# Making the mean of the FFN weights' absolutes inside the ninth query tile of an attention and ternary-FFN kernel

**Profile.** One profiled execution on the slowest core, in us unless ns is written; L12 is line 12 of the kernel. 1 busy time (PEld: TensorE's weight loads), 2 busy tenths in 40 slices (PEclk: granted clock), 3 DMA queues, 4 the chain that ended last, 5 costly groups with the idle time before them and its releaser, 6 DMA issues.

```text
span 732.8 us, 17610 instructions
## 1 busy us (share of the span) xinstructions
PE 679.0 (93%) x5834; PEld 416.6 (57%) x5834; DVE 579.0 (79%) x1355; ACT 497.9 (68%) x1151; POOL 348.0 (47%) x568
## 2 busy tenths in 40 slices
PE   6959699999999999899999999999889999999994
PEld 3435466667667667666766766766434444444441
DVE  5778788788888888778888888887678888888863
ACT  4668567566666666487787787787756766667671
POOL 2156356556556556365465565564413343343431
PEclk9988999999999999899999999999999999999998
DMA  8977133533433433314425425424122323222231
GB/s 294 337 237 252 22 115 53 130 101 71 128 96 77 123 88 90 114 38 137 126 40 136 121 45 136 117 49 130 30 44 58 67 62 86 57 72 57 72 79 42
DMA packets 121332, 75.61 MB, mean 103 GB/s; under 512 B 103505, under 2 KB 106961, under 8 KB 121297
## 3 DMA queue, kind: packets, MB, share of 16 engines
q1 hardware_dynamic: 117968, 64.71, 34.0%
q0 software_dynamic: 3328, 10.49, 4.4%
HBM read 46.03 MB, written 4.19 MB: 69 GB/s over the span
## 4 chain that ended last, share of the span: by engine, by line
PE 30%; issue 19%; POOL 17%; ACT 13%; DVE 11%; DMA 4%; SPq 3%; POOLq 0%; ACTq 0%; DVEq 0%
PE bank L671 15%; PE bank L683 7%; POOL pr_all L1101 5%; POOL tA L1070 5%; POOL qrt L1073 4%; DMA tern<-in_wo 3%; ACT pr_all L892 3%; ACT win L861 2%; PE bank L592 2%; POOL cs_sb L1044 2%; DVE mx L1514 2%; DVE tB L1481 2%; DVE win L1488 2%; PE bank L666 2%; DVE x_all L1628 1%
## 5 line engine op out<-in xcount | busy, mean ns | idle before, releaser
L592 PE MATMUL bank<-vo,win 128*128 128x512 f16 x768 | 176.4, 379 | 0.4 <-DVE win L1488 0.4
L892 ACT ACTIVATE pr_all<-bank,nm,factors 128x96 f32<-128x96 f32 x256 | 106.9, 427 | 93.7 <-DVE nm L1517 93.7
L592 PEld LDWEIGHTS bank<-vo,win 128*128 128x128 f16 x768 | 73.2, 98 | 76.9 <-DVE win L1488 0.6
L671 PE MATMUL bank<-tern,xnT 128*128 128x512 bf16 x512 | 116.1, 380 | 0.0
L1070 POOL TENSOR_TENSOR tA<-tA,tB 128x256 f32<-128x256 f32 x64 | 49.6, 776 | 135.8 <-DVE tB L1481 135.8
L1488 DVE TENSOR_TENSOR win<-bank,win 128x512 f16<-128x512 f32 x64 | 44.2, 691 | 57.9 <-ACT win L861 57.9
L671 PEld LDWEIGHTS bank<-tern,xnT 128*128 128x128 bf16 x512 | 47.5, 98 | 60.1 <-issue 7.2
L1105 POOL TENSOR_TENSOR psplit<-pr_all,psplit 128x384 f16<-128x384 f32 x64 | 58.5, 914 | 48.3 <-ACT psplit L867 48.3
L540 PE MATMUL bank<-qcs,projw 128*128 128x128 f16 x768 | 75.7, 220 | 0.0
L1663 DVE SCALAR_TENSOR_TENSOR vo<-bank,small,vo 128x512 f32<-128x512 f32 x64 | 46.5, 748 | 27.0 <-ACT vo L955 15.7
L683 PE MATMUL bank<-tern,vo 128*128 128x512 bf16 x256 | 60.1, 379 | 0.8 <-ACT vo L990 0.8
(11 more groups left out here) (248 smaller groups left out, 1590.5 us busy)
## 6 DMA issues: line engine op xcount, KB each, us to landing
stage<-in_gate SPq DMA_DIRECT2D x16, 512.0 KB, 4.1
stage<-in_val SPq DMA_DIRECT2D x16, 512.0 KB, 4.8
stage<-in_outw SPq DMA_DIRECT2D x16, 512.0 KB, 5.6
tern<-in_wo SPq DMA_DIRECT2D x1, 4096.0 KB, 21.7
vo<-in_ctxT SPq DMA_DIRECT2D x3, 1024.0 KB, 9.1
stage<-in_uqT SPq DMA_DIRECT2D x1, 1536.0 KB, 15.2
vo<-in_ctxT SPq DMA_DIRECT2D x4, 256.0 KB, 4.7
pt_sb<-psplit SPq DMA_TRANSPOSE x64, 3.1
```

Source lines behind the costliest of these rows:

```text
L592: mm = nc.tensor.matmul(ps_out[:, :], ol[u % 2][:, q, j, :], vo[:, h, w, :], start=(h + w + q == 0), stop=(h == H - 1 and w == 1))
L671: mm = nc.tensor.matmul(ps[half][:, :], xqT[:, k, :], w[:, k, c * 512:(c + 1) * 512], start=False, stop=(k == KD - 1))
L892: ins = nc.scalar.activation(pr[u % 2][:, j * KW:(j + 1) * KW], ps_s[u % 2][:, j * KW:(j + 1) * KW], ACT.Exp, scale=sexp, bias=nm[u % 2][: ...
```

**Timings so far.**

| | before |
|---|---|
| time, median of three (lowest to highest) | 732.91 us (732.71 to 733.98) |
| the profiled execution, its own time and its span | 734.55 us, 732.8 us |
| granted TensorE clock, mean of the span | 0.98 |
| busy share: TensorE, VectorE, ScalarE, GpSimd | 93%, 79%, 68%, 47% |

**Task.**

```python
def bit_linear(x, w, b):
    gamma_x = jnp.clip(jnp.max(jnp.abs(x), axis=-1, keepdims=True), 1e-05, None)
    scale_x = 127.0 / gamma_x
    x_dq = jnp.clip(jnp.round(x * scale_x), -128.0, 127.0) / scale_x
    gamma_w = jnp.clip(jnp.mean(jnp.abs(w)), 1e-05, None)
    w_dq = jnp.clip(jnp.round(w / gamma_w), -1.0, 1.0) * gamma_w
    return jnp.einsum('bsd,hd->bsh', x_dq, w_dq) + b

x = x + attention(layernorm(x), ctx, token_ids)      # 2048 tokens, 512 wide, 16 heads
xn = layernorm(x)
x = x + bit_linear(silu(bit_linear(xn, gate_w, gate_b)) * bit_linear(xn, val_w, val_b), out_w, out_b)
```

**Patch.** The matmul by ones moves into unit 0 of tile 8, after that unit's projections, with another bank for its output; TensorE's wait for the means goes. VectorE makes the means and their reciprocals in the same unit before it waits for the exponentials, and the biases' splits at the unit's end. Tile 8 stands alone ahead of its loop on TensorE and VectorE. ScalarE's wait for the reciprocals moves to its first rounding of each tile. The work itself is the same.

```diff
@@ -593,7 +593,7 @@
                                                   start=(h + w + q == 0), stop=(h == H - 1 and w == 1))
                     mm.then_inc(ended or S["op_done"], 1)
 
-                def tile(i, first=False, last=False):
+                def tile(i, first=False, last=False, means=False):
                     for u in range(NU):
                         U, g = i * NU + u, u // W
                         scores(i, u)
@@ -609,6 +609,9 @@
                             if g == 2 and last:
                                 pe.wait_ge(S["kv_ready"], T)
                                 turn_xq(0)
+                        if means and u == 0:
+                            pe.wait_ge(S["asum_red"], 1)
+                            nc.tensor.matmul(ps_pt[:, 0:NM], ones[:, :], asum1[:, :], start=True, stop=True).then_inc(S["gam_ps"], 1)
                         if not (first and u <= 1):
                             out_proj(U - 2, i if u > 1 else i - 1, (u - 2) % NU)
                         if not (first and u == 0):
@@ -626,11 +629,8 @@
                 tile(0, first=True)
                 with pe.Fori(1, WCH) as i:
                     tile(i)
-                pe.wait_ge(S["asum_red"], 1)
-                pe.wait_ge(S["qc_ready"], WCH + 1)
-                nc.tensor.matmul(ps_prep[:, 0:NM], ones[:, :], asum1[:, :], start=True, stop=True).then_inc(S["gam_ps"], 1)
-                pe.wait_ge(S["gam_a"], 1)
-                with pe.Fori(WCH, T - 1) as i:
+                tile(WCH, means=True)
+                with pe.Fori(WCH + 1, T - 1) as i:
                     tile(i)
                 tile(T - 1, last=True)
                 U = T * NU
@@ -870,6 +870,7 @@
                 def round_w(i, m):
 
                     if m == 0:
+                        act.wait_ge(S["bias_step"], 1)
                         act.wait_ge(S["st_ld"], (i + 1) * 16 * NM)
                     nc.scalar.activation(stage[:, m, :], stage[:, m, :], ACT.Identity, scale=rgam[:, m:m + 1],
                                          bias=magic[:, 0:1]).then_inc(S["w_round"], 1)
@@ -930,7 +931,6 @@
                 tile(0, first=True, sums=True)
                 with act.Fori(1, WCH) as i:
                     tile(i, sums=True)
-                act.wait_ge(S["bias_step"], 1)
                 with act.Fori(WCH, T - 1) as i:
                     tile(i, terns=True)
                 tile(T - 1, last=True, terns=True)
@@ -1503,7 +1503,32 @@
                                             pr[r][:, 0:HU * KW].rearrange("p (j k) -> p j k", j=HU),
                                             psplit[:, 0, :].rearrange("p (j k) -> p j k", j=HU)[:, :, 0:KW], ALU.subtract).then_inc(S["p_split"], 1)
 
-                def tile(i, first=False, last=False):
+                stepb = [0]
+
+                def stepped_b(ins):
+                    ins.then_inc(S["bias_step"], 1)
+                    stepb[0] += 1
+                    dve.wait_ge(S["bias_step"], stepb[0])
+
+                def weight_means():
+
+                    dve.wait_ge(S["gam_ps"], 1)
+                    nc.vector.tensor_scalar(gam[:, :], ps_pt[:, 0:NM], 1.0 / (DM * HID), 1e-5, ALU.mult, ALU.max).then_inc(S["gam_a"], 1)
+                    dve.wait_ge(S["gam_a"], 1)
+                    stepped_b(nc.vector.reciprocal(rgam[:, :], gam[:, :]))
+
+                def split_biases():
+
+                    dve.wait_ge(S["b_ld"], 32)
+                    for m in range(2):
+                        stepped_b(nc.vector.tensor_scalar(b_sb[:, m, :], b_sb[:, m, :], rgam[:, m:m + 1], None, ALU.mult))
+                    stepped_b(nc.vector.tensor_copy(bsplit[:, 0, :, :], b_sb[:, :, :]))
+                    stepped_b(nc.vector.tensor_tensor(brest[:, :, :], b_sb[:, :, :], bsplit[:, 0, :, :], ALU.subtract))
+                    stepped_b(nc.vector.tensor_copy(bsplit[:, 1, :, :], brest[:, :, :]))
+                    stepped_b(nc.vector.tensor_tensor(b_sb[:, :, :], brest[:, :, :], bsplit[:, 1, :, :], ALU.subtract))
+                    stepped_b(nc.vector.tensor_copy(bsplit[:, 2, :, :], b_sb[:, :, :]))
+
+                def tile(i, first=False, last=False, means=False):
                     for u in range(NU):
                         U, g = i * NU + u, u // W
                         sc3 = ps_s[u % 2][:, 0:HU * KW].rearrange("p (j n) -> p j n", j=HU)
@@ -1532,6 +1557,8 @@
                             rope_mul(i, g + 1)
                         elif W == 1 and not last:
                             rope_mul(i + 1, 0)
+                        if means and u == 0:
+                            weight_means()
                         if W == 1 and ends:
                             take_keys(i + 1)
                         if W == 1 and u == 1 and not last:
@@ -1568,6 +1595,8 @@
                             latent_out(U - 1, (u - 1) % 2)
                         if u == 0 and W > 1:
                             keys_low(i)
+                        if means and u == 0:
+                            split_biases()
                         if u == 1 and not first:
                             add_out(i - 1, S["op_done"], i * NU)
                         if u == W and not last:
@@ -1594,27 +1623,8 @@
 
                 dve.wait_ge(S["sums_done"], NM * WCH)
                 nc.vector.tensor_reduce(asum1[:, :], asum[:, :, :], AX.X, ALU.add).then_inc(S["asum_red"], 1)
-                dve.wait_ge(S["gam_ps"], 1)
-                nc.vector.tensor_scalar(gam[:, :], ps_prep[:, 0:NM], 1.0 / (DM * HID), 1e-5, ALU.mult, ALU.max).then_inc(S["gam_a"], 1)
-                dve.wait_ge(S["gam_a"], 1)
-
-                stepb = [0]
-
-                def stepped_b(ins):
-                    ins.then_inc(S["bias_step"], 1)
-                    stepb[0] += 1
-                    dve.wait_ge(S["bias_step"], stepb[0])
-
-                dve.wait_ge(S["b_ld"], 32)
-                stepped_b(nc.vector.reciprocal(rgam[:, :], gam[:, :]))
-                for m in range(2):
-                    stepped_b(nc.vector.tensor_scalar(b_sb[:, m, :], b_sb[:, m, :], rgam[:, m:m + 1], None, ALU.mult))
-                stepped_b(nc.vector.tensor_copy(bsplit[:, 0, :, :], b_sb[:, :, :]))
-                stepped_b(nc.vector.tensor_tensor(brest[:, :, :], b_sb[:, :, :], bsplit[:, 0, :, :], ALU.subtract))
-                stepped_b(nc.vector.tensor_copy(bsplit[:, 1, :, :], brest[:, :, :]))
-                stepped_b(nc.vector.tensor_tensor(b_sb[:, :, :], brest[:, :, :], bsplit[:, 1, :, :], ALU.subtract))
-                stepped_b(nc.vector.tensor_copy(bsplit[:, 2, :, :], b_sb[:, :, :]))
-                with dve.Fori(WCH, T - 1) as i:
+                tile(WCH, means=True)
+                with dve.Fori(WCH + 1, T - 1) as i:
                     tile(i)
                 tile(T - 1, last=True)
                 chunk(0, 0, 0)
```

**Forecast.** TensorE was taken to set the pace, with VectorE close behind. The sum was -5.4 (wait and half clock) + 0.4 (small matmul) + 1.5 (splits) = -3.5 us, giving 729.4 us, between 728.0 and 731.7 us.

**Outcome.** About level: a run takes 0.33% less time than it did.

| | before | changed |
|---|---|---|
| time, median of 21 runs each, taken together (lowest to highest) | 733.98 us (730.80 to 736.34) | 731.53 us (730.22 to 734.03) |
| the profiled execution, its own time and its span | 734.55 us, 732.8 us | 730.98 us, 729.2 us |

The ratio is 0.9967 with a 95% interval of 0.9957 to 0.9976: the kernel became faster by 2.4 us, between 1.8 and 3.2 us. The medians of the table differ by 2.45 us, the two profiled spans by 3.6 us.

The account below looks back on a forecast made before the run.

Parts of the forecast that it names:

- the clock's term: Tile 8's unit 0 on TensorE: without the wait the clock stays at 1.00, saving the 2.8 us tile 8 was long.
- The gap goes: TensorE between tiles 7 and 8: the wait goes; with the half clock behind it, this saves 5.4 us.
- The small matmul on TensorE's path: Matmul by ones, now in tile 8: stays on TensorE's path and gives back 0.39 us or somewhat less.
- The means themselves fit into VectorE's wait for the exponentials: VectorE in tile 8's unit 0: making the means fits into idle time, with no term in the sum.
- The splits of the biases: Seven VectorE instructions before unit 1's first step, 1.6 us long: 1.5 us of it reaches unit 2 through the rope row.
- The prediction's way to a slower kernel: Tile 8: new hole lowers clock (2.8 us), VectorE's delay recurs (1.6), issue waits 0.5 at four units: 735.8 us; slower 0.05.

**Why the direction and the mechanism were right and the clock's term was too large.**

The kernel became faster because TensorE no longer waits between tiles 7 and 8 (1.87 us for the sums and 0.83 us for the means, with the small matmul between them) and no longer runs a part of tile 8's first unit at half clock behind that stop; something over a third of this was given back by the biases' splits in the next unit. In numbers, with the length of the half clock that two of three profiles show: -2.70 (start of tile 8) - 1.35 (its unit 0) + 1.6 (its unit 1) = -2.45 us. The medians of 21 runs each differ by 731.53 - 733.98 = -2.45 us; that the two agree to the hundredth is luck, as the interval goes from 1.8 to 3.2 us. The prediction said -3.5 us.

- **The gap goes.** Tile 8 was to start as close behind tile 7 as other tiles do. It starts 27.55 us behind it instead of 30.25, in both profiles of the changed kernel: -2.70 us, where the prediction's sum had 2.6 (30.25 less the 27.66 us of a usual tile). Right.
- **The clock stays up.** The prediction priced the half clock at 2.8 us, by the tile lengths of one execution. That the clock would hold was right: the windows of tile 8 show 1.00 (2.4 GHz) in the changed kernel and 0.50 (1.2 GHz) in the kernel before, each time behind a gap in which TensorE had run one small matmul. The price was what the prediction had wrong. In the profiled execution unit 0 of tile 8 took 9.02 us; in two further executions of the same kernel, with the same gap, it took 7.81 and 7.82 us, because the clock fell later and came back sooner: tile 8's first matmul took 0.48 us in the first and 0.32 us in the other two, and at 310 to 311 us the clock was still 0.50 in the first and 1.00 in the others. The changed kernel takes 6.47 us. So the term is 1.35 us in two of three executions and 2.55 us in the one that the prediction read. It is the clock that made unit 0 long: with nine matmuls put into the gap and both waits kept, tile 8 started as late as before (30.26 us), the clock stayed at 1.00, and unit 0 took 6.53 us; the kernel took 0.9986 (0.9975 to 0.9996) of the time before. The clock fell around the start of tile 8 in all four profiles with the unfilled wait for the sums, and in none of the four in which the wait was filled or gone.
- **The small matmul on TensorE's path** was taken as 0.4 us. It runs for 0.34 us at the full clock, yet unit 0 with it takes 6.47 us and unit 0 of the next tile in the kernel before 342.00 - 335.54 = 6.46 us. It cost nothing that shows, so this term was too large as well, the other way. The means themselves fit into VectorE's wait for the exponentials, as forecast: behind them 0.38 us of it were left.
- **The splits of the biases** were taken as 1.5 us, because they stand ahead of VectorE's first step of the next unit and TensorE's scores wait for what VectorE makes there. Unit 1 takes 8.22 instead of 6.59 to 6.63 us: 1.6 us. The maximum, VectorE's first step for its scores, starts 3.42 instead of 1.75 us behind the unit's first matmul. Right, and shown by moving them: one step earlier on VectorE, partly into time in which it sat idle, unit 1 took 7.39 us, and the maximum started 0.82 us sooner.
- **No new fall of the clock, and no added waits for issue in the tile that stands alone.** The prediction's way to a slower kernel, 735.8 us, needed a fall of the clock in the new hole, the splits' delay once more in the next unit, and 0.5 us of waiting for issue at each unit of tile 8. The 0.91 us hole ahead of unit 2 did not lower the clock (1.00 in all windows of tile 8 in both profiles). Unit 2 takes 8.06 and 7.95 us, and 8.01 to 8.14 us before. TensorE waits for issue once, ahead of tile 8 (0.39 and 0.52 us), about what it waits for the rope row ahead of other tiles (0.4 to 0.7 us). Tiles 9 to 14 take 165.98 to 166.19 us in every kernel. None of the three came.
- **The wait that mattered most** is the one for the partial sums. With only the wait for the means taken away TensorE still stood for 2.00 us, the clock still fell to 0.50 in the one profile taken, and tiles 7 and 8 took 58.97 us, 0.6 us less than in two of the profiles of before. The change pays because it moves the matmul itself away from the end of the sums.

The predicted time, 729.4 us, lies 2.1 us under the measured 731.53. Half of that, 733.98 - 732.91 = 1.07 us, is the time of before, whose median over 21 runs is higher than the median of three that the prediction began with; the other half, 1.05 us, is the sum. In it the clock's term was 1.45 us too large, and the 0.4 us for the small matmul, which cost nothing, made up for a part of that. So the time came out as near as it did partly because two errors ran against each other, and it lies 0.2 us below the upper end of the range, 731.7 us.

The two profiled spans, 732.8 and 729.2 us, suggest 3.6 us for the change. Tiles 7 and 8 make up 60.75 - 57.07 = 3.68 us of it, and the rest of the spans comes out even. 1.2 us of the 3.68 are the longer half clock of that one execution of before; against its other two, tiles 7 and 8 of the changed kernel save 59.56 - 57.06 = 2.5 us, which is the timed difference.

The Trainium skill, "TensorE: Matmul & The Clock Gate", section "What's actually happening", says that the hardware watches TensorE's activity in a window that runs freely and does not start anew with the kernel, so that the moment at which the clock rises varies with where the first matmul falls in it. The traces are in line with that, though they do not show the window: the same gap was followed by a unit of 9.02 us once and of 7.8 us twice, and the same wait of 2.17 us in tile 15 of the changed kernel by a clock of 0.52 once and of 1.00 another time. Why the clock fell in one execution and not in another stays open here.

What stays open too is how often each length of the half clock occurs. Three profiles of before and the timed differences (2.4 us for the change, 1.0 us for the filled gap) speak for the shorter as the usual one, no more.

**What to carry to other kernels.**

A stop of the engine that sets the pace costs its length and what the clock loses behind it; the first repeats to 0.01 us from execution to execution, the second does not, so it is priced from several executions or given as a range from the shortest to the longest. Work that was hidden behind a stop comes into the open when the stop goes: the splits were hidden before and cost 1.6 us after, two thirds of what the change gained in the end. Put such work where its engine waits for another one, and count only what is left of that idle time once the steps behind it have moved.

**What the runs showed of the hardware that was not expected.**

- The granted clock is no fixed consequence of a gap. Behind one and the same wait of 2.17 us in tile 15 the changed kernel had a clock of 0.63 and 0.52 in two windows of one execution and 1.00 in another; that unit took 7.99 and 6.84 us, and of these 1.15 us 0.4 were left at the end of the kernel (231.57 and 231.15 us from tile 15 on).
- With only the wait for the means taken away the clock was 0.50 behind a wait of 2.00 us, the small matmul of 0.38 us and another 0.20 us, while a wait of 2.17 us in tile 15 of the same execution left it at 1.00; in the changed kernel it stayed at 1.00 behind the hole of 0.91 us. Over all eight profiles the wait in tile 15, 2.12 to 2.30 us, was followed by half clock in two.
- The setup and the first tile vary by more than most of these effects: the third unit of tile 0 starts between 92.87 and 94.97 us in the eight profiles, while from there to tile 7 all take 181.05 to 181.23 us, and tiles 9 to 14 agree within 0.21 us. A stretch between two marks within one execution shows what whole spans hide.
